# Another order for VectorE, ScalarE and TensorE in the ternary layer of a four-stage kernel, from the rotation of token tile 1 on

### What is the reference?

```python
def act_quant(x):
    scale = 127.0 / jnp.clip(jnp.max(jnp.abs(x), axis=-1, keepdims=True), EPS)
    q = jnp.clip(jnp.round(x * scale), -128.0, 127.0) / scale
    return x + jax.lax.stop_gradient(q - x)
def weight_quant(w):
    scale = jnp.clip(jnp.mean(jnp.abs(w)), EPS)
    q = jnp.clip(jnp.round(w / scale), -1.0, 1.0) * scale
    return w + jax.lax.stop_gradient(q - w)
def h_bitlinear(x, w):
    return jnp.einsum('bsh,oh->bso', act_quant(fwht(x)), weight_quant(w))
...
gate, up = h_bitlinear(h, w_gate), h_bitlinear(h, w_up)
return h_bitlinear(jax.nn.silu(gate) * up, w_down)
```

### Which lines change?

Three lists are put in another order; no instruction is added or taken away, and nothing else is changed. On ScalarE and VectorE it holds for batches 0 to 2 alone, on TensorE for all four.

```diff
@@ ScalarE, phase_b
                 first_part(b, 2)
-                scaled_inner(b, 0)
+                if not more:
+                    scaled_inner(b, 0)
                 for g in range(1, 4):
                     rotated_rows(b, 1, g)
-                if not more:
+                if more:
+                    scaled_inner(b, 0)
+                else:
                     chunk_out(0, 2)
@@ VectorE, phase_b
                 second_stage(b, 2)
+                if more:
+                    quantised_tokens(b + 1)
                 inner_scales(b, 0)
                 second_part_of(b, 2, 1)
-                if more:
-                    quantised_tokens(b + 1)
                 second_stage(b, 3)
                 quantised_inner(b, 0)
                 if more:
+                    quantised_tokens_t(b + 1)
+                    inner_scales(b, 1)
+                    second_part_of(b, 3, 1)
                     scale_diagonals(b + 1)
-                    quantised_tokens_t(b + 1)
-                second_part_of(b, 3, 1)
-                inner_scales(b, 1)
+                else:
+                    second_part_of(b, 3, 1)
+                    inner_scales(b, 1)
                 quantised_inner(b, 1)
@@ TensorE, phase_b
                 inner_rotated(b, 2, 1)
+                inner_rotated(b, 2, 2)
                 inner_quantised_transposed(b, 0)
-                inner_rotated(b, 2, 2)
+                inner_rotated(b, 2, 3)
                 down_projected(b, 0)
-                inner_rotated(b, 2, 3)
```

### What did one profiled run look like?

One profiled execution on the slowest core, in us unless ns is written; L12 is line 12 of the kernel. 1 busy time (PEld: TensorE's weight loads), 2 busy tenths in 40 slices (PEclk: granted clock), 3 DMA queues, 4 the chain that ended last, 5 costly groups with the idle time before them and its releaser, 6 DMA issues.

```text
span 1654.5 us, 24666 instructions
## 1 busy us (share of the span) xinstructions
PE 1568.1 (95%) x8251; PEld 1051.2 (64%) x8278; DVE 948.3 (57%) x1540; ACT 715.5 (43%) x1166; POOL 700.7 (42%) x479
## 2 busy tenths in 40 slices
PE   6879999999989999999998899999999999999998
PEld 3565657565754333434333778888888888888886
DVE  6998979797888898888885522222222222222221
ACT  5885645555546777767676211111111111111111
POOL 1224261534523126254464765670872170930074
PEclk9889999999999999999999899999999999999999
DMA  9189800000231445343430634323520323410088
GB/s 356 66 305 386 296 1 1 1 1 1 83 96 36 122 138 148 91 128 118 145 115 28 226 109 149 132 76 131 186 77 26 140 76 127 154 62 26 26 144 212
DMA packets 90946, 196.18 MB, mean 119 GB/s; under 512 B 7154, under 2 KB 9075, under 8 KB 90227
## 3 DMA queue, kind: packets, MB, share of 16 engines
q1 hardware_dynamic: 71746, 156.68, 28.2%
q0 software_dynamic: 7168, 17.04, 4.5%
q10 hardware_dynamic: 11952, 21.43, 3.9%
HBM read 113.28 MB, written 81.32 MB: 118 GB/s over the span
## 4 chain that ended last, share of the span: by engine, by line
PE 75%; DVE 15%; ACT 3%; issue 3%; POOL 2%; DMA 1%; another core or an unknown queue 0%; SPq 0%; DVEq 0%; POOLq 0%; ACTq 0%
PE psum L2970 13%; PE psum L2972 13%; PE psum L2971 13%; PE psum L2613 7%; PE psum L2824 6%; PE psum L2813 5%; DVE neg_max L2088 4%; PE psum L2658 3%; PE psum L2787 3%; PE psum L2993 2%; PE psum L2628 2%; DVE inner_rotated_t_second L1952 1%; DMA x_tiles<-in_x 1%; DVE inner_t L1947 1%; DVE inner_t L1946 1%
## 5 line engine op out<-in xcount | busy, mean ns | idle before, releaser
L2088 DVE TENSOR_REDUCE neg_max<-psum 128x2 f32<-128x1024 f32 x248 | 292.0, 1220 | 43.1 <-PE psum L2787 40.8
L1447 ACT ACTIVATE probabilities<-psum 128x512 f32<-128x512 f32 x512 | 269.8, 604 | 82.3 <-PE psum L2813 77.7
L2230 DVE TENSOR_TENSOR expert_inner<-psum,expert_inner 128x512 f32<-128x512 f32 x78 | 54.0, 692 | 384.6 <-ACT expert_inner L1552 384.6
L2970 PE MATMUL psum<-expert_weight_parts,sorted_tokens_t_first 128*128 x624 | 251.0, 402 | 3.9 <-issue 2.1
L2972 PE MATMUL psum<-expert_weight_parts,sorted_tokens_t_second 128*128 x624 | 247.7, 397 | 0.0
L2971 PE MATMUL psum<-expert_weight_parts,sorted_tokens_t_first 128*128 x624 | 247.7, 397 | 0.0
L1552 ACT ACTIVATE expert_inner<-psum 128x512 f32<-128x512 f32 x78 | 46.7, 598 | 392.4 <-PE psum L2972 392.4
L2813 PE MATMUL psum<-query_rows,key_rows 50*128 50x512 f32 x512 | 182.8, 449 | 5.9 <-ACT probabilities L1447 2.2
L2787 PE MATMUL psum<-key_rows,query_rows 48*128 48x512 f32 x496 | 175.8, 482 | 7.1 <-DVE neg_max L2088 3.2
L2824 PE MATMUL psum<-probabilities,value_and_one 128*32 128x512 f32 x1024 | 139.4, 617 | 1.5 <-ACT probabilities L1447 0.9
L2970 PEld LDWEIGHTS psum<-expert_weight_parts,sorted_tokens_t_first 128*128 128x128 f32 x624 | 118.3, 190 | 31.6 <-issue 4.9
(11 more groups left out here) (317 smaller groups left out, 2974.7 us busy)
## 6 DMA issues: line engine op xcount, KB each, us to landing
sorted_x<-zero_rows SPq DMA_DIRECT2D x9, 3960.0 KB, 30.7
w_of_odd_expert<-in_L_ffn_w SPq DMA_DIRECT2D x8, 2048.0 KB
wo_of_expert<-in_L_ffn_wo SPq DMA_DIRECT2D x7, 2048.0 KB, 8.6
query_rows<-query_rows_of_units SPq DMA_DIRECT2D x64, 192.0 KB, 3.7
w_of_even_expert<-in_L_ffn_w SPq DMA_DIRECT2D x6, 2048.0 KB, 10.4
sorted_tokens<-sorted_x ACTq DMA_DIRECT2D x39, 264.0 KB, 2.7
sorted_y<-expert_out ACTq DMA_DIRECT2D x39, 256.0 KB, 2.1
query_rows_of_units<-dims_first SPq DMA_DIRECT2D x32, 256.0 KB
```

What stands on the lines that cost most here:

```text
L1447: nc.scalar.activation(prob[t % 2][:, i * SEQ:(i + 1) * SEQ], ring(("score", n)), ACT.Exp, scale=HD ** -0.5).then_inc(c_e, 1)
L2088: nc.vector.tensor_reduce(of_pair[:, p, st, :], ring(("max", (m, i))).rearrange("p (h n) -> p h n", h=2), AX.X, ALU.max, negate=True).then ...
L2230: nc.vector.tensor_tensor(h, bank[2 * half + 1], h, ALU.mult).then_inc(e_h, 1)
L2970: nc.tensor.matmul(out_bank, hi[:, cols], w_r[:, bass.ds(w_at, 512)], start=start, stop=False)
```

### How fast was the old version?

| | us |
|---|---|
| median of 3 runs | 1655.52 (1652.31 to 1658.40) |
| the profiled execution | 1656.3 |
| its span, first to last instruction | 1654.5 |
| TensorE busy (PE), share of the span | 1568.1, 95% |
| VectorE (DVE) | 948.3, 57% |
| ScalarE (ACT) | 715.5, 43% |
| GpSimd (POOL) | 700.7, 42% |

### What was expected?

TensorE was taken as the bound, busy 25.81 of 28.60 us, idle for VectorE's tokens and copies and ScalarE's integers. Three batches' 8.7 plus batch 3's 1.1, 9.8 off 1656.3, gave 1646.5 (1642 to 1652.5).

### What happened to the run time?

New time over old: 0.9942, so faster.

| | us |
|---|---|
| before, median of 4 runs | 1655.44 (1652.31 to 1658.40) |
| the changed kernel, median of 4 runs | 1642.76 (1641.60 to 1643.76) |
| ratio, changed to before | 0.9942, 95% interval 0.9923 to 0.9961 |
| forecast | 1646.5 (1642 to 1652.5), faster |
| the profiled execution of the changed kernel, its span | 1643.14, 1641.3 |

The changed kernel is faster by 0.6%, at the least 0.4% by the interval. Unedited and run again it gave 1644.58 (6 runs) with a ratio of 0.9939 (0.9919 to 0.9958).

The account below looks back on a forecast made before the run.

Parts of the forecast that it names:

- The two idle times: TensorE's idle 1.45 us before the token transposes and 1.05 before tile 0's down product, for VectorE's tokens and copies.
- The gain of a batch: In batches 0 to 2 TensorE's spread scales start at 196.16 instead of 199.07, 2.91 us gained each.
- The 3.33: Length in us taken for tile 0's down product on TensorE, from the second tile's, ending at 196.16.
- Batch 3: TensorE's part alone: the fourth quarter fills a 1.7 us wait, then VectorE sets the pace; gain 1.1 (0 to 1.7).
- The sum: Three batches' 8.7 us and batch 3's 1.1 make 9.8, taken from the profiled 1656.3 to give 1646.5.
- The move on ScalarE: Scaling tile 0 behind three copies of tile 1's rows costs nothing, as its factor comes only at 183.8.
- B: Rival: GpSimd holds VectorE's copies out of PSUM, losing 0.8 of each 2.91; gain 7.4, 1648.9 us; chance 0.06.
- C: Rival: VectorE and GpSimd alternate whole instructions in batch 2, which loses 3.1 us; gain 3.8, 1652.5; chance 0.08.
- the slack of 1.5: Time in us between VectorE's diagonals done at 194.6 and TensorE's spread scales wanting them at 196.16.
- D: Rival: the time returns in the next gate stage, paced by VectorE or ScalarE; only 1.1 us left, 1655.2; chance 0.05.
- E: Rival, slower: every VectorE instruction lets a waiting GpSimd instruction go first; 9.1 us lost, 1665.4; chance 0.03.
- The rule that spoke against it: VectorE with two SBUF inputs and GpSimd lock each other out for whole instructions; batch 2 then gives 1652.5 us.

Follow-up runs that it names:

- experiment 4: The changed kernel with VectorE's rounding of the tokens put back behind the row maxima and L1955; 1653.18 us, ratio 0.9991, period 88.20.
- experiment 6: The changed kernel with TensorE's transposes of tile 0 moved ahead of both quarters of tile 2; 1646.96 us, ratio 0.9953, period 86.40.
- Experiment 8: The changed kernel with ScalarE's copy of the integers cut in two halves, each started after its eight transposes; 1644.63 us, ratio 0.9938.
- the change again: The changed kernel run once more, unedited; 1644.58 us (6 runs), ratio 0.9939, rest of the span after the last down product 1164.5.
- experiment 5: The changed kernel with ScalarE's scaling of tile 0 put back ahead of the three copies of tile 1's rows; 1646.17 us, ratio 0.9953.
- experiment 7: The kernel before, in its old orders, with GpSimd's subtraction L871 split in two of half the columns; 1653.21 us, ratio 0.9997.

### Why was the prediction right?

**The two idle times.** Both were read rightly: the waits for the tokens and the copies are gone, and 25.86 of 26.00 us are busy. The tokens carry most (1.93, experiment 4).

**The gain of a batch.** 2.91 was forecast, 2.72 came. The token transposes (0.87), the three quarters (5.57 for 5.56) and the transposes (0.88) are as replayed. One term was too small, and it is the whole difference of 0.19. The copy ends 2.99 after the transposes' start (189.56 to 190.67 + 1.88), as replayed; from its end to the spread scales it is 3.51 and not 3.33. The 3.33 was taken from a down product with a quarter behind it. With a quarter behind it, the next start comes 3.27 after the down product's (456.76 to 460.03, batch 3 of the changed kernel); ahead of the spread scales it comes after 3.46 or 3.47, with a wait ahead of it or without (experiment 6).

**Batch 3.** 1.1 was forecast, 1.2 came (98.5 to 97.3). That VectorE would set the pace behind the wait was the reason given, and the changed kernel shows it: up to the transposes of tile 2 the batch had won 1.6 (83.94 from its first gate product before, 82.36 now), and then TensorE waited 0.3 for VectorE's `neg_max`, where it had not waited before. It was these maxima, and not the row maxima of tile 3 that the prediction named. Experiment 8 shows the same limit: TensorE came earlier still and waited 2.0 for them.

**The sum.** Three times 2.72 and 1.25 (98.52 − 97.27) are 9.4 of the 9.8 forecast. The last down product starts 9.7 earlier, 0.3 of it because tile 1's rotation ended at 183.12 instead of 183.42, ahead of the moved instructions of TensorE. The medians differ by 12.7, the ratio says 9.6. The rest of the span was 3.5 shorter in the one profiled execution; it scatters by 7.6 over all executions, with TensorE's granted clock (the change again). The profiled execution of the changed kernel had a mean clock of 0.985, that of the kernel before 0.982. So 9.6 is what bears on the prediction. That the median came out at 1642.76, only 0.8 above the low end of the range, is most likely that scatter: the same kernel run again gave 1644.58.

**What cost nothing.** The move on ScalarE was priced at zero, as a cost, and it cost nothing. But it was worth more than that: without it, 0.37 would be lost (experiment 5), because the new place of the tokens makes the factor late.

**The rivals.** B: the copies beside L871 took 1.28; out. C: the diagonals beside L1002 took 1.22 for four, not 2 us each; out. They were not quite free: 0.35 more than in batch 0, which the slack of 1.5 took. D: the gate stage is busy 45.70 of 45.90; out. E: the maxima beside L871 took 2.33; out.

**The rule that spoke against it.** Beside L871, a subtraction with two inputs in SBUF, the diagonals and VectorE's subtraction were held until it ended, and experiment 7 shows one instruction of each engine in turn. This agrees with the Trainium skill, "SBUF — State Buffer", section "Who interferes with whom", as do the copies and maxima that were not held. Beside L1002, which works on one tile and two scalars, a subtraction (364.93, inside the first L1002) lost nothing, nor did that L1002; there the trace does not agree with a lock for the whole instruction, and the measurement decides. The four diagonals lost 0.35 together beside the next L1002, which was stretched from 2.07 to 2.86; what is shared there, no run shows.

### What carries over to other kernels?

When a helper engine holds another's instructions, look first for instructions of the held engine that go through beside it, put those there, and put ahead of it what a third engine wants next. Splitting the holding instruction won nothing in three batches here and 1.1 us in the fourth. A move on one engine makes its results later for another: move that engine's waiting instruction behind what it would block. And read a small gain from a period that repeats in the trace, in a stretch where the granted clock is the same; whole runs here scatter with the clock by more than most of these edits are worth.

### What did the runs show that was not expected?

GpSimd and VectorE take turns by the instruction: between two GpSimd halves (189.55 to 190.86, 190.81 to 192.10) exactly one diagonal gets in (the second, held from 189.63 for 1.31) and the next is held again, for 1.33. The same GpSimd half is stretched from 1.30 to 2.32 us when VectorE's subtraction has the turn.

A list of waits can leave short waits out. For the changed kernel it names two of 1.3 us for ScalarE's copy, both in batch 3; a copy in two halves of 1024 columns, each started behind its own eight transposes, won 0.47 us in every other batch, in two waits of 0.23 that the list does not have.

A granted clock of 0.50 for 3.4 us, in one execution of experiment 8, took 1.27 us on eight matmuls and hid what the edit had won in one wait of batch 3.
